# An FP4 quantiser split between VectorE and ScalarE, with a new job order

## The edit

The quantiser of x and of the hidden rows is split. A first half on VectorE finds the block maxima and scales; ScalarE makes the magnitudes with an activation `Abs`; a second half on VectorE rounds with two `scalar_tensor_tensor` that hold the clamp from below, and rescales with the negated scale. The scales, the scaled rows and the magnitudes have two buffers each. TensorE's list of jobs, ScalarE's order and VectorE's order are new. In SyncE's order the loads of the angles come a group ahead, and the store of v and the stores of the parts come in a new order. The weights still go through the old `fp4`, which is, before and after:

The diff, cut to its core:

```diff
-FP4_LINKS = 8
+MAGIC = 2.0 ** 22
+def fp4_scaled(nc, link, src, amax, nscale, inv, scaled):
+    shape = [src.shape[0], src.shape[1] // FP4_BLOCK, FP4_BLOCK]
+    blocks = src.rearrange("p (n b) -> p n b", b=FP4_BLOCK)
+    link(nc.vector.tensor_reduce(amax, blocks, AX.X, ALU.max, apply_absolute_value=True))
+    link(nc.vector.tensor_scalar(nscale, amax, -1.0 / 6.0, -1e-12, ALU.mult, ALU.min))
+    link(nc.vector.reciprocal(inv, nscale))
+    return nc.vector.scalar_tensor_tensor(out=scaled.rearrange("p (n b) -> p n b", b=FP4_BLOCK), in0=blocks,
+                                          scalar=-FP4_DOWN, in1=inv.unsqueeze(2).broadcast_to(shape),
+                                          op0=ALU.mult, op1=ALU.mult)
+def fp4_rounded(nc, link, scaled, magic, nscale, out):
+    shape = [out.shape[0], out.shape[1] // FP4_BLOCK, FP4_BLOCK]
+    link(nc.vector.scalar_tensor_tensor(out=scaled, in0=magic, scalar=1.25 * MAGIC, in1=scaled,
+                                        op0=ALU.max, op1=ALU.add))
+    link(nc.vector.scalar_tensor_tensor(out=scaled, in0=magic, scalar=1.25 * MAGIC, in1=scaled,
+                                        op0=ALU.max, op1=ALU.subtract))
+    return nc.vector.tensor_tensor(out.rearrange("p (n b) -> p n b", b=FP4_BLOCK),
+                                   scaled.rearrange("p (n b) -> p n b", b=FP4_BLOCK),
+                                   nscale.unsqueeze(2).broadcast_to(shape), ALU.mult)
+FP4_LINKS = 5
...
-        scaled = sb("scaled", [P, INNER])
-        magic = sb("magic", [P, INNER])
+        nscale = sb("nscale", [P, 2, INNER // FP4_BLOCK])
+        scaled = sb("scaled", [P, 2, INNER])
+        magic = sb("magic", [P, 2, INNER])
...
         def jobs(more):
-            step = [("gu", 0, 0), ("gu", 1, 0), ("v", 1, 0), ("v", 2, 0), *turned_hidden(0), ("gu", 2, 0), ("down", 0, 0),
-                    *turned_hidden(1), ("gu", 3, 0), ("down", 1, 0), ("v", 3, 0), *turned_hidden(2),
-                    ("x", 0, 1), ("x", 1, 1), ("down", 2, 0), ("qk", 0, 1), ("qk", 1, 1), ("qk", 2, 1), ("qk", 3, 1),
-                    *turned_hidden(3), ("xq", 0, 1), ("v", 0, 1), ("down", 3, 0), ("xq", 1, 1)]
+            step = [("gu", 0, 0), ("v", 1, 0), ("gu", 1, 0), ("gu", 2, 0), *turned_hidden(0), ("gu", 3, 0), ("v", 2, 0),
+                    ("down", 0, 0), ("v", 3, 0), *turned_hidden(1), ("h0", 2, 0), ("x", 0, 1), ("h1", 2, 0), ("x", 1, 1),
+                    ("down", 1, 0), ("qk", 0, 1), ("qk", 1, 1), ("qk", 2, 1), ("down", 2, 0), ("h0", 3, 0),
+                    ("xq", 0, 1), ("h1", 3, 0), ("qk", 3, 1), ("v", 0, 1), ("down", 3, 0), ("xq", 1, 1)]
             return [job for job in step if more or not job[2]]
...
+            def magnitude(n, par, w):
+                act.wait_ge(scaled_ready, n + 1)
+                nc.scalar.activation(magic[:, par, 0:w], scaled[:, par, 0:w], ACT.Abs, scale=MAGIC).then_inc(magic_ready, 1)
             def group(g, more):
-                for kind, t, ahead in jobs(more):
-                    if kind == "gu":
-                        act.wait_ge(gu_full, g * GT + t + 1)
-                        nc.scalar.activation(silu[:, t % 2, :], gu[:, t % 2, 0:INNER], ACT.Silu).then_inc(silu_ready, 1)
-                        if t == 1 and more:
-                            act.wait_ge(ln_ready, 2)
-                            for u in range(GT):
-                                norm(g + 1, u)
-                    elif kind != "down":
-                        take(g, more, kind, t, ahead)
-                    if (kind, t) == ("h1", 0):
-                        act.wait_ge(rope_ready, g + 2)
-                        act.wait_ge(parts_stored, g * (PARTS * 4 * 16) + 1)
-                        nc.scalar.copy(parts[:, 0, :, :], raw[:]).then_inc(part1_ready, 1)
-                    if (kind, t) == ("h1", 1):
-                        act.wait_ge(rest_ready, g + 2)
-                        nc.scalar.copy(parts[:, 1, :, :], turned[:]).then_inc(part2_ready, 1)
+                def taken(kind, *tiles, ahead=0):
+                    for t in tiles:
+                        if more or not ahead:
+                            take(g, more, kind, t, ahead)
+                def norms(*tiles):
+                    for u in tiles:
+                        if more:
+                            norm(g + 1, u)
+                def gate(t):
+                    act.wait_ge(gu_full, g * GT + t + 1)
+                    nc.scalar.activation(silu[:, t % 2, :], gu[:, t % 2, 0:INNER], ACT.Silu).then_inc(silu_ready, 1)
+                def magnitude_h(t):
+                    magnitude(g * QUANTISED + HALVES + t, t % 2, INNER)
+                def magnitude_x(half):
+                    if more:
+                        magnitude(g * QUANTISED + HALVES + GT + half, half, HALF * DIM)
+                if more:
+                    act.wait_ge(ln_ready, 2)
+                norms(0, 1)
+                gate(0)
+                norms(2)
+                taken("v", 1)
+                magnitude_h(0)
+                gate(1)
+                gate(2)
+                taken("h0", 0)
+                taken("h1", 0)
+                magnitude_h(1)
+                act.wait_ge(rope_ready, g + 2)
+                act.wait_ge(parts_stored, g * (PARTS * 4 * 16) + 1)
+                nc.scalar.copy(parts[:, 0, :, :], raw[:]).then_inc(part1_ready, 1)
+                gate(3)
+                magnitude_h(2)
+                taken("v", 2)
+                norms(3)
+                taken("v", 3)
+                taken("h0", 1)
+                taken("h1", 1)
+                taken("h0", 2)
+                taken("x", 0, ahead=1)
+                taken("h1", 2)
+                magnitude_h(3)
+                taken("x", 1, ahead=1)
+                magnitude_x(0)
+                taken("qk", 0, 1, ahead=1)
+                act.wait_ge(rest_ready, g + 2)
+                nc.scalar.copy(parts[:, 1, :, :], turned[:]).then_inc(part2_ready, 1)
+                taken("qk", 2, ahead=1)
+                taken("h0", 3)
+                taken("xq", 0, ahead=1)
+                taken("h1", 3)
+                magnitude_x(1)
+                taken("qk", 3, ahead=1)
+                taken("v", 0, ahead=1)
+                taken("xq", 1, ahead=1)
...
             for kind, t, ahead in lead:
+                if kind == "xq":
+                    magnitude(t, t, HALF * DIM)
                 take(None, None, kind, t, ahead)
...
-            def quantise_x(g, half, before=None):
+            def scaled_to(n, par, src):
+                w = src.shape[1]
+                b = w // FP4_BLOCK
+                fp4_scaled(nc, link, src, amax[:, 0:b], nscale[:, par, 0:b], inv[:, 0:b],
+                           scaled[:, par, 0:w]).then_inc(scaled_ready, 1)
+            def rounded_to(n, par, out):
+                w = out.shape[1]
+                dve.wait_ge(magic_ready, n + 1)
+                return fp4_rounded(nc, link, scaled[:, par, 0:w], magic[:, par, 0:w],
+                                   nscale[:, par, 0:w // FP4_BLOCK], out)
+            def halves_of(a, half):
+                return a[:, half * HALF:(half + 1) * HALF, :].rearrange("p t k -> p (t k)")
+            def scale_x(g, n, half):
                 dve.wait_ge(xn_ready, g * GT + HALF * (half + 1))
-                if before is not None and half:
+                scaled_to(n, half, halves_of(xn, half))
+            def round_x(n, half, before=None):
+                if before is not None and not half:
                     wait_full(dve, before - 1, True, ("xq", 1, 1))
-                w = HALF * DIM
-                b = w // FP4_BLOCK
-                src, dst = (a[:, half * HALF:(half + 1) * HALF, :].rearrange("p t k -> p (t k)") for a in (xn, xq))
-                fp4(nc, link, src, dst, amax[:, 0:b], scale[:, 0:b], inv[:, 0:b], scaled[:, 0:w],
-                    magic[:, 0:w]).then_inc(xq_ready, 1)
+                rounded_to(n, half, halves_of(xq, half)).then_inc(xq_ready, 1)
...
-            def hidden(g, more, t):
+            def scale_h(g, t):
+                n = g * QUANTISED + HALVES + t
                 dve.wait_ge(silu_ready, g * GT + t + 1)
+                dve.wait_ge(scaled_ready, n)
                 nc.vector.tensor_tensor(hid[:], silu[:, t % 2, :], gu[:, t % 2, INNER:GU], ALU.mult).then_inc(gu_free, 1)
                 dve.wait_ge(gu_free, g * GT + t + 3)
+                scaled_to(n, t % 2, hid[:])
+            def round_h(g, more, t):
                 if t >= 2:
                     wait_full(dve, g, more, ("h1", t - 2, 0))
-                b = INNER // FP4_BLOCK
-                fp4(nc, link, hid[:], hq[:, t % 2, 0:INNER], amax[:, 0:b], scale[:, 0:b], inv[:, 0:b],
-                    scaled[:, 0:INNER], magic[:, 0:INNER]).then_inc(hq_ready, 1)
+                rounded_to(g * QUANTISED + HALVES + t, t % 2, hq[:, t % 2, 0:INNER]).then_inc(hq_ready, 1)
...
-            quantise_x(0, 0)
-            quantise_x(0, 1)
+            scale_x(0, 0, 0)
```

(67 more changed lines are left out.)

## What the kernel has to compute

```python
def fp4_quant_dequant(x):                      # blocks of 16 along the last dimension
    xb = x.reshape(shape[:-1] + (shape[-1] // BLOCK, BLOCK))
    scale = jnp.max(jnp.abs(xb), axis=-1, keepdims=True) / 6.0
    scale = jnp.maximum(scale, jnp.float32(1e-12))
    xn = xb / scale
    idx = jnp.searchsorted(_MID, jnp.abs(xn))  # grid 0, 0.5, 1, 1.5, 2, 3, 4, 6
    q = _GRID[idx] * jnp.sign(xn) * scale
    return q.reshape(shape)
def fp4_linear(x, w):
    return jnp.einsum('bsk,nk->bsn', fp4_quant_dequant(x), fp4_quant_dequant(w))
def ffn(x, w_gate, w_up, w_down):
    h = jax.nn.silu(fp4_linear(x, w_gate)) * fp4_linear(x, w_up)
    return fp4_linear(h, w_down)
xn = _layernorm(x)
return x + attention(xn, Wq, Wk, Wv, Wo) + ffn(xn, w_gate, w_up, w_down)
```

## The kernel as it stood

| | the kernel before |
|---|---|
| measured | 2844.45 us (2842.87 to 2848.71) |
| the profiled execution, and its span | 2848.84 us, 2847.1 us |
| busy over the span: PE, DVE, ACT, POOL | 90%, 86%, 55%, 1% |
| first stage | from the start to about 960 us |
| mean granted TensorE clock | 0.972 of full speed |

### One profiled run, no edit

One profiled execution on the slowest core, in us unless ns is written; L12 is line 12 of the kernel. 1 busy time (PEld: TensorE's weight loads), 2 busy tenths in 40 slices (PEclk: granted clock), 3 DMA queues, 4 the chain that ended last, 5 costly groups with the idle time before them and its releaser, 6 DMA issues. The chain is left out here.

```text
span 2847.1 us, 55753 instructions
## 1 busy us (share of the span) xinstructions
PE 2575.9 (90%) x14690; PEld 1158.0 (41%) x14690; DVE 2438.7 (86%) x5485; ACT 1574.6 (55%) x3212; POOL 15.9 (1%) x7
## 2 busy tenths in 40 slices
PE   4688888888888689999999999999999999999989
PEld 2355555455555223333333333333333333333327
DVE  8999989989999788988988988888888888888813
ACT  1233333333333047677777777677677777766762
POOL 0000000000000100000000000000000000000000
PEclk8899999999999679999999999999999999999999
DMA  5111211211121321121111111121120120110007
GB/s 171 45 45 58 73 44 56 77 44 50 58 69 45 110 65 31 46 59 29 49 57 31 47 58 32 45 61 28 49 61 28 49 61 24 53 54 7 7 24 216
DMA packets 174768, 157.90 MB, mean 55 GB/s; under 512 B 53360, under 2 KB 153456, under 8 KB 174576
## 3 DMA queue, kind: packets, MB, share of 16 engines
q1 hardware_dynamic: 174576, 155.39, 18.5%
HBM read 95.81 MB, written 58.72 MB: 54 GB/s over the span
## 5 line engine op out<-in xcount | busy, mean ns | idle before, releaser
L957 ACT ACTIVATE prob<-score 128x512 f32<-128x512 f32 (+3 forms) x2560 | 1189.5, 540 | 556.9 <-PE score L893 312.9
L1001 DVE TENSOR_REDUCE top<-tile 128x1 f32<-128x512 f32 x1536 | 969.1, 683 | 116.7 <-PE tile L865 111.8
L865 PE MATMUL tile<-ks,qs 96*128 96x512 bf16 (+3 forms) x2560 | 851.2, 357 | 32.6 <-POOL ks L981 15.1
L888 PE MATMUL score<-qs,ks 99*128 99x512 bf16 (+3 forms) x2560 | 815.2, 350 | 25.3 <-ACT prob L957 11.6
L908 PE MATMUL acc<-prob,vs 128*32 128x512 f32 (+3 forms) x5120 | 600.0, 541 | 0.4 <-ACT prob L957 0.4
L1006 DVE CUSTOM_DVE_ANT_0 tile<-tile,mask 128x128 f32<-128x128 f32 (+3 forms) x1024 | 473.0, 520 | 68.0 <-PE tile L865 59.9
L865 PEld LDWEIGHTS tile<-ks,qs 96*128 96x128 bf16 x2560 | 239.0, 98 | 524.5 <-DVE top L1001 210.4
L888 PEld LDWEIGHTS score<-qs,ks 99*128 99x128 bf16 x2560 | 247.8, 97 | 372.7 <-ACT prob L957 263.5
L310 PE MATMUL gu<-wguT,xT 128*128 128x512 f32 (+1 forms) x768 | 311.8, 559 | 0.2 <-ACT xT L413 0.2
L893 PE MATMUL score<-identb,maskb 128*128 128x128 bf16 x1024 | 213.9, 220 | 0.0
L310 PEld LDWEIGHTS gu<-wguT,xT 128*128 128x128 f32 x768 | 142.8, 191 | 144.9 <-issue 123.7
(11 more groups left out here) (99 smaller groups left out, 1806.7 us busy)
## 6 DMA issues: line engine op xcount, KB each, us to landing
qkp<-parts SPq DMA_DIRECT2D x192, 128.0 KB
qs<-qkp SPq DMA_DIRECT2D x384, 64.0 KB, 2.6
ks<-qkp SPq DMA_DIRECT2D x384, 64.0 KB, 2.5
vscr<-vt SPq DMA_DIRECT2D x16, 1024.0 KB, 7.3
vs<-vscr SPq DMA_DIRECT2D x16, 1024.0 KB, 6.3
x_all<-in_x SPq DMA_DIRECT2D x16, 512.0 KB, 8.9
oscr<-ot SPq DMA_DIRECT2D x64, 128.0 KB, 1.7
att<-oscr SPq DMA_DIRECT2D x64, 128.0 KB, 2.7
```

Source lines behind the costliest of these rows:

```text
L865: mm = nc.tensor.matmul(bank[:, h * width:(h + 1) * width], qs[par][0:ROWS, h0 + h, q0:q0 + P], ks[par][0:ROWS, h0 + h, k0:k0 + width], st ...
L888: mm = nc.tensor.matmul(bank[:, 0:width], ks[par][0:ROWS_M, h, kb * P:(kb + 1) * P], qs[par][0:ROWS_M, h, qb * GROUP + off:(qb + 1) * GROU ...
L957: nc.scalar.activation(prob[:, k % PROB_SLOTS, 0:width], score[:, k % SCORE_SLOTS, 0:width], ACT.Exp, scale=HEAD ** -0.5).then_inc(probs_r ...
L1001: nc.vector.tensor_reduce(top[:, j, h0, c:c + 1], bank, AX.X, ALU.max).then_inc(tile_taken, 1)
```

## A guess before measuring

VectorE bounds the first stage; freed of 6.5 us per group, it leaves TensorE's 47.4 us plus waiting, about 50 us. Sixteen groups gain 5.6 us each, 90 us, taken as 84 after the ends: 2760 us, range 2732 to 2795.

## Measured

Run time went down by 2.9%.

The changed kernel takes 2764.12 us, the median of four runs (2762.78 to 2764.61), against 2846.28 us (2842.87 to 2848.71) for the kernel before on the same chip: a ratio of 0.9711, 95% interval 0.9695 to 0.9728. The prediction was 2760 us, 2732 to 2795, so it held. The span of the profiled execution is 2762.3 us; before it was 2847.1.

The account below looks back on a forecast made before the run.

Parts of the forecast that it names:

- VectorE bounds the stage.: First stage: VectorE, busy 51.0 us of each 55.6 us group with 2.7 us waiting for silu, sets the time.
- VectorE is freed of 6.5 us.: Each first-stage group: six quantisations lose two magnitude passes, 5.9 us, and chain links, 0.6 us; VectorE falls to about 45.
- three fewer links in each quantisation: VectorE's instruction chain in each of a group's six quantisations gets three links shorter, adding 0.6 us per group saved.
- 0.89 us was assumed: VectorE's rounding: each three-operand pass priced like the wide tensor_tensor it replaces, 0.89 us.
- TensorE's 47.4 us is then the floor, two to three microseconds of waiting stay, a period of about 50 us.: First-stage groups after the change: TensorE's 47.4 us of work plus 2 to 3 us waiting, period about 50 us.
- The first rounding of a group has nothing to cover ScalarE's turn.: Start of each group: rounding stands right behind its scaling, so ScalarE's turn is uncovered; one reason TensorE waiting stays.
- Two uncovered exchanges in the lead-in: Before the first group: two exchanges with ScalarE go uncovered, part of the step from 90 to 84 us gain.
- 6 us for both ends: Lead-in's two uncovered exchanges and a last group without a quantiser of the next x cut 90 us to 84.
- Abs needs a table load at each exchange: ScalarE, six exchanges a group: 1.283 us per load, 12.2 us if VectorE waits for all, about 2935 us; slower 0.04.
- The sum, 84 us less: Whole kernel: 5.6 us in each of sixteen groups, 90 us, taken as 84 us after the two ends.

## Review

### Why the prediction was right

**The main cause.** Six times per group of the first stage VectorE no longer makes the magnitude for the FP4 rounding (two passes of 527 ns for 704 columns, 427 for 512). In a group in which TensorE's clock stays up, VectorE's work fell from 50.4 to 43.8 us, and TensorE, with 45.9 and then 45.5 us of work, waits 2.8 us in place of 8.2. With the two passes put back into the changed kernel it took 2852 us, no better than before; with them left out of the old kernel, nothing else touched, it took 2778 us. The new order and the split are what lets ScalarE do that work: the same arithmetic, unsplit and in the old order, took 2853 us. There VectorE waited 0.87 us for ScalarE in each of six quantisations, 5.2 us of the 6.5 saved, and TensorE's clock fell in every group but the first, which made twelve q and k products take 7.11 us in place of 5.42 and undid the rest. Without that fall a group would take about 53.0 us (an estimate, 54.67 less 1.7), against 48.3 in the changed kernel.

**The shares.** In means, 54.97 to 48.84 us is 4.6 us from the passes, 1.9 from the new order and split (50.36 to 48.47 us, both without magnitudes), less 0.4 when ScalarE makes the magnitudes. Of that 0.4 only 0.1 shows in groups at the full clock; the rest is that the clock fell in six groups and not in three. These shares hold in that sequence only: with the order first, it is worth 0.4 us and the passes 6.1, because in the new order with the old passes the clock fell in every group. At the full clock the sequence makes no difference: the passes are worth 3.8 us in either order (54.07 to 50.27; 52.1 to 48.28, where idle work held TensorE's clock), the order and the split 2.0 to 2.1 (54.07 to 52.1; 50.27 to 48.19). Part of this last share belongs to the new arithmetic, which needs one scale instruction less in each quantisation: without magnitudes VectorE is busy 44.5 us per group in the old kernel and 43.7 in the new.

**"VectorE bounds the stage."** Right: with the two passes alone taken out of the old kernel, VectorE's work fell by 5.8 us per group and the mean period by 4.6 us, 3.8 of it in groups at the full clock (54.07 to 50.27), the rest because TensorE's clock no longer fell.

**"VectorE is freed of 6.5 us."** Right in size, 50.4 less 43.8, in part by luck. The passes are 5.8 of it. The 0.6 us that the prediction added for three fewer links in each quantisation are idle time and not work; what fell beside the passes is one small scale instruction in each quantisation, which the prediction had not counted (44.5 us of work in the old kernel without magnitudes, 43.7 in the new). A three-operand pass took 885 to 892 ns where 0.89 us was assumed.

**"TensorE's 47.4 us is then the floor, two to three microseconds of waiting stay, a period of about 50 us."** The mechanism is right, the sizes a little off. The prediction took 500 us for nine groups, 55.6 us each, where the mean period was 54.97. And the 47.4 us were no fixed amount of work: a group has 45.9 us of it at the full clock and 47.5 where the clock has fallen, the same products then taking 7.02 us in place of 5.42. After the change TensorE is busy for 46.1 us in the mean (424.87 in 450, times 48.84) and waits 2.7, so the period is 48.84 us and the gain 6.1 us, not 5.6. Both periods of the prediction were too long, and in the difference that cancels in part.

**Which engine the path runs over.** In the changed kernel neither bounds a group alone. Taking 2.1 us of VectorE's work out of the later part of the group (the third bf16 part of q and k) changed nothing, 2764 us; taking the one uncovered exchange of 0.86 us out of the first part gave 0.1 us per group at the full clock, the rest turned into waiting for silu. Yet the old passes, put back, cost 3.8 us per group with TensorE's clock held up. So of the 5.9 us put back 3.8 came onto the path, and the rest disappeared in VectorE's waits. TensorE, which waits 2.7 us per group, is the tighter of the two (VectorE is idle for some 5); that the path runs over it for most of a group is argued from that and was not tried.

**"The first rounding of a group has nothing to cover ScalarE's turn."** True as a wait (0.86 us in each group), but worth almost nothing, as just said.

**"Two uncovered exchanges in the lead-in", 6 us for both ends.** The net is near, 7.3 us (10.3 lost ahead of the first group, 3.0 won behind the last), but the waits were larger than thought: VectorE waits 13.0 us for the first magnitude, which ScalarE makes behind its copies of q, k and v, and 2.5 us for the first silu, which stands behind the norms of the next group.

**"Abs needs a table load at each exchange", the way to 2935 us.** It did not happen: magnitudes took 794 ns, and no table load stands at their line. The Trainium skill, page ScalarE: Activation LUTs, section Table sets: the hidden batching unit, says that cheap functions, abs among them, are in every table set; the trace agrees, with 16 loads in 450 us, eight at the norm, eight at silu and none at the magnitude.

The sum, 84 us less, came to 82.2 us between the medians and 84.8 us between the spans, because a larger gain per group (92.0 us in fifteen periods) met a larger loss at the ends.

**What stays open.** Whether the changed kernel would gain from the same idle work for TensorE was not tried; six of its fifteen groups are 1.1 to 1.6 us longer than the others. Nor was the new list tried without the split, or the split with single buffers, so their shares of the 1.9 us are not known. Nor was the new order of loads and stores in SyncE's list tried by itself.

### What to carry to other kernels

Moving an elementwise step to an idle engine pays only when the round trip is covered: here six exchanges with 0.87 us of waiting each took back 5.2 of the 6.5 us saved, and splitting the operation in two halves, with other work between them in a new order, won them back. When the busiest engine is relieved, expect the runner-up's floor plus a few microseconds of handing over, and price the lead-in as well, where nothing covers the exchange. A new job order is hard to judge with the old work in it: alone it gained 0.4 us per group, on top of the lighter quantiser 1.9, and the difference was TensorE's clock. So compare periods at the same granted clock before you share out a gain.

### What the runs showed of the hardware

TensorE's clock can cost a kernel in which VectorE is the busier engine. Filling those waits with 24 idle transposes, 2.95 us of extra work per group, made the kernel about 1% faster (ratio 0.9905 against 1.0007). In the kernel before, a wait of 2.7 us ahead of the q and k products was followed by a fallen clock in some groups and not in others (7.02 or 5.42 us), which is why its groups have two lengths; with the new arithmetic unsplit in the old order, one of 2.31 us was followed by it in every group but the first (7.11 us). So the length of that wait alone does not tell. The Trainium skill, page TensorE: Matmul & The Clock Gate, section Part 1: The HAM clock gate, says that the gate sets the engine's clock by how busy it has recently been; the runs agree, since in those two waits idle work alone kept the clock at 1.00.

A `scalar_tensor_tensor` in fp32 cost the same as a `tensor_tensor`, 892 ns for 704 columns, so a clamp put into its first operation is free; the two-operand `tensor_scalar` cost 527 ns.
